# The last quantised layer of a one-core transformer block: clipping after the turn instead of before it, with work moved between VectorE and ScalarE

### What is the reference?

```python
x = x + _L1_xattn_ref(_layernorm(x, axis=-1), ctx_1024, ctx_1024, mask_BxS_bk1)
x = x + _L1_ffn_ref(_layernorm(x, axis=-1), L1_ffn_weight_int8, L1_ffn_weight_scale, L1_ffn_bias)

def _L1_ffn_ref(x, weight_int8, weight_scale, bias):
    x2 = x.reshape(-1, K)
    x_scale = jnp.maximum(jnp.abs(x2).max() / 127.0, EPS)          # one scale for all 16 x 112 tokens
    x_int8 = jnp.clip(jnp.round(x2 / x_scale), -128, 127).astype(jnp.int8)
    acc_i32 = jax.lax.dot_general(x_int8, weight_int8.T, ...)      # 256 x 256
    out = acc_i32.astype(jnp.float32) * x_scale * weight_scale.T
    return (out + bias).reshape(B, S, -1)
```

### What was edited?

- The integers are no longer clipped before they are rounded. They are rounded alone, turned, and clipped by VectorE in the copy out of the bank (clip_turned); ScalarE had made that copy without clipping (xi_out).
- VectorE writes two of four ratios in each group, also in the last one, where it had written all four; ScalarE writes the others.
- out_scale (128x2) is written by ScalarE instead of GpSimd. GpSimd writes a tile that nothing reads (behind).
- ScalarE centres the last sequence too; VectorE had done that one. The first of the two Sqrt instructions moves ahead of the last four centrings on ScalarE.
- TensorE turns the integers of the last group ahead of the products of the group before, and the first answers ahead of the last products; the idle transposes become 58, 6 and 4 from 66, 10 and 9.

The declarations of semaphores are left out of the diff.

```diff
@@ -622,7 +621,7 @@
 
             return FFN_PIECE if not is_slot(s) else EXPERT_PIECE + 2 * (s - FIRST_SLOT)
 
-        VECTOR_RATIOS = (2, 2, 2, GB)
+        VECTOR_RATIOS = (2, 2, 2, 2)
 
 
         @block.sync
@@ -863,10 +862,9 @@
 
             eng.wait_ge(scale_step, 2)
             eng.partition_all_reduce(abs_all[:, :], abs_row[:, :], P, bass.bass_isa.ReduceOp.max).then_inc(all_max, 1)
-            eng.wait_ge(late_loaded, 16 * 3)
-            eng.wait_ge(scale_step, 4)
-            eng.tensor_scalar(out_scale[:, :], ws_col[:, :], x_scale[:, 0:1], None, ALU.mult) \
-               .then_inc(out_scale_ready, 1)
+
+            eng.wait_ge(abs_zeroed, 2)
+            eng.tensor_scalar(behind[:, :], ident[:, 0:KT], 1.0, None, ALU.mult)
 
 
         @block.scalar
@@ -1154,33 +1152,31 @@
                     normalise_group(t // GB + 1, t % GB)
                 if t >= 5:
                     centre(t - 5)
-            attn_out(B - 1)
-            for t in range(B - 5, B - 1):
-                centre(t)
-            eng.wait_ge(abs_zeroed, 2)
-            for cols in (slice(0, B - 4), slice(B - 4, B)):
+            def last_root(cols):
+
                 eng.wait_ge(norm4.step, min(2 * cols.stop + 1, 2 * B))
                 eng.activation(norm4.var[:, cols], norm4.moments[:, cols, 1], ACT.Sqrt, bias=eps_col[0:S, 0:1]) \
                    .then_inc(root_ready, 1)
 
+            attn_out(B - 1)
+            centre(B - 5)
+            eng.wait_ge(abs_zeroed, 2)
+            last_root(slice(0, B - 4))
+            for t in range(B - 4, B):
+                centre(t)
+            last_root(slice(B - 4, B))
+
 
             def ratios(i):
 
                 if i >= 2:
-                    eng.wait_ge(clip_ready, i - 1)
+                    eng.wait_ge(rounded_ready, i - 1)
                 for j in range(VECTOR_RATIOS[i], GB):
                     b = GB * i + j
                     o = eng.activation(ratio[i % 2][:, j * D:(j + 1) * D], x_all[:, b, :], ACT.Identity,
                                        scale=ratio_scale[:, b:b + 1], bias=ratio_shift[:, b:b + 1])
                 o.then_inc(ratio_ready, 1)
 
-            def xi_out(i):
-                eng.wait_ge(xi_turned, i + 1)
-                if i >= 2:
-                    eng.wait_ge(acc_ready, KT * (i - 1))
-                eng.activation(xi_t[i % 2][:, :, :], bank_b[i % 2][:, 0:KT * GT]
-                               .rearrange("p (k t) -> p k t", k=KT), ACT.Copy).then_inc(xi_t_ready, 1)
-
             def answers_out(i):
 
                 for part in (slice(0, GT),) if i < NG - 1 else (slice(0, 2 * S), slice(2 * S, GT)):
@@ -1193,16 +1189,12 @@
             ratios(0)
             ratios(1)
             ratios(2)
-            xi_out(0)
-            xi_out(1)
+            eng.wait_ge(late_loaded, 16 * 3)
+            eng.activation(out_scale[:, :], ws_col[:, :], ACT.Copy, scale=x_scale[:, 0:1]).then_inc(out_scale_ready, 1)
+            ratios(3)
             eng.wait_ge(out_scale_ready, 1)
-            eng.wait_ge(late_loaded, 16 * 3)
-            answers_out(0)
-            xi_out(2)
-            answers_out(1)
-            xi_out(NG - 1)
-            answers_out(NG - 2)
-            answers_out(NG - 1)
+            for i in range(NG):
+                answers_out(i)
 
 
         @block.vector
@@ -1725,8 +1717,7 @@
 
             def largest_rest(t):
 
-                if t < B - 1:
-                    eng.wait_ge(centred_ready, t + 1)
+                eng.wait_ge(centred_ready, t + 1)
                 eng.tensor_reduce(extreme[:, t:t + 1], centred[t % CENTRED], AX.X, ALU.max, apply_absolute_value=True) \
                    .then_inc(extreme_step, 1)
 
@@ -1786,13 +1777,8 @@
             eng.wait_ge(x2_added, B)
             norm_stats(norm4, B - 1, B - 1)
             last_moments(B - 1)
-            eng.wait_ge(extreme_step, B - CENTRED)
-            eng.wait_ge(norm4.step, 2 * B)
-            eng.tensor_scalar(centred[(B - 1) % CENTRED], x_all[:, B - 1, :], norm4.moments[:, B - 1, 0:1], None,
-                              ALU.subtract).then_inc(last_centred, 1)
             largest_rest(B - 3)
             largest_rest(B - 2)
-            eng.wait_ge(last_centred, 1)
             largest_rest(B - 1)
             eng.wait_ge(root_ready, 2)
             eng.reciprocal(norm4.rstd, norm4.var[:, :]).then_inc(norm4.step, 1)
@@ -1826,16 +1812,22 @@
 
             def quantise(i):
 
-                if VECTOR_RATIOS[i] < GB:
-                    eng.wait_ge(ratio_ready, i + 1)
+                eng.wait_ge(ratio_ready, i + 1)
                 eng.wait_ge(own_ratio_ready, sum(VECTOR_RATIOS[:i + 1]))
-                eng.tensor_scalar(ratio[i % 2][:, :], ratio[i % 2][:, :], QMAX, -QMAX - 1.0, ALU.min, ALU.max) \
-                   .then_inc(clipped, 1)
-                eng.wait_ge(clipped, i + 1)
                 if i >= 3:
                     eng.wait_ge(xi_turned, i - 2)
                 eng.tensor_scalar(xi[i % 3][:, :, :].rearrange("s g d -> s (g d)"), ratio[i % 2][:, :],
-                                  ROUND_MAGIC, ROUND_MAGIC, ALU.add, ALU.subtract).then_inc(clip_ready, 1)
+                                  ROUND_MAGIC, ROUND_MAGIC, ALU.add, ALU.subtract).then_inc(rounded_ready, 1)
+
+
+            def clip_turned(i):
+
+                eng.wait_ge(xi_turned, i + 1)
+                if i >= 2:
+                    eng.wait_ge(acc_ready, KT * (i - 1))
+                eng.tensor_scalar(xi_t[i % 2][:, :, :], bank_b[i % 2][:, 0:KT * GT]
+                                  .rearrange("p (k t) -> p k t", k=KT), QMAX, -QMAX - 1.0, ALU.min, ALU.max) \
+                   .then_inc(xi_t_ready, 1)
 
             def add_answers(i):
 
@@ -1849,10 +1841,16 @@
             eng.wait_ge(scale_step, 6)
             own_ratios(0)
             own_ratios(1)
-            for i in range(NG):
-                quantise(i)
-                if i + 2 < NG:
-                    own_ratios(i + 2)
+            quantise(0)
+            own_ratios(2)
+            quantise(1)
+            clip_turned(0)
+            own_ratios(3)
+            quantise(2)
+            clip_turned(1)
+            quantise(3)
+            clip_turned(2)
+            clip_turned(3)
             for i in range(NG):
                 add_answers(i)
 
@@ -2304,12 +2302,12 @@
                 for _ in range(times):
                     eng.transpose(GROUP_BANKS[0][:, 0:P], ident[:, :], ident[:, :])
 
-            turn_identity(66)
+            turn_identity(58)
 
             def turn_integers(i):
                 if i == 0:
                     eng.wait_ge(ident_b_ready, 1)
-                eng.wait_ge(clip_ready, i + 1)
+                eng.wait_ge(rounded_ready, i + 1)
                 if i >= 2:
                     eng.wait_ge(xi_t_ready, i - 1)
                 for a in range(KT * GB):
@@ -2342,19 +2340,19 @@
                                               out_t[i][:, k, a * S:(a + 1) * S], ident[:, :])
                     m.then_inc(out_turned, 1)
 
-            for i in range(NG):
-                turn_integers(i)
-                if i == 0:
-                    turn_identity(10)
-                if i >= 1:
-                    products(i - 1)
-                if i == 1:
-                    turn_identity(9)
-                if i >= 2:
-                    turn_answers(i - 2)
-            products(NG - 1)
-            turn_answers(NG - 2)
-            turn_answers(NG - 1)
+            turn_integers(0)
+            turn_identity(6)
+            turn_integers(1)
+            products(0)
+            turn_identity(4)
+            turn_integers(2)
+            products(1)
+            turn_integers(3)
+            products(2)
+            turn_answers(0)
+            products(3)
+            for i in range(1, NG):
+                turn_answers(i)
 
 
 # ---- launch: one core; numpy only lays the arrays out ----
```

More of the change, by code:

```diff
@@ L167, in build_program @@
         out_scale = sb("out_scale", [P, KT])
+        behind = sb("behind", [P, KT])
         abs_row = sb("abs_row", [P, 1])
@@ L343, in build_program @@
         centred_ready = sem("centred_ready")
-        last_centred = sem("last_centred")
         root_step = sem("root_step")
@@ L375, in build_program @@
         ratio_ready = sem("ratio_ready")
-        clip_ready = sem("clip_ready")
+        rounded_ready = sem("rounded_ready")
         own_ratio_ready = sem("own_ratio_ready")
-        clipped = sem("clipped")
         xi_turned = sem("xi_turned")
```

### What did one profiled run look like?

One profiled execution on the slowest core, in us unless ns is written; L12 is line 12 of the kernel. 1 busy time (PEld: TensorE's weight loads), 2 busy tenths in 40 slices (PEclk: granted clock), 3 DMA queues, 4 the chain that ended last, 5 costly groups with the idle time before them and its releaser, 6 DMA issues.

```text
span 912.6 us, 19767 instructions
## 1 busy us (share of the span) xinstructions
PE 896.5 (98%) x6741; PEld 791.6 (87%) x6741; DVE 595.6 (65%) x1604; ACT 538.1 (59%) x1286; POOL 262.9 (29%) x354
## 2 busy tenths in 40 slices
PE   8899999999999999999999999999999999999997
PEld 7788888998888898889888888987898999998776
DVE  7688666667666667665766666666774666438767
ACT  4665655566555655655566555566572555456875
POOL 1443343333433343442443343244000000033200
PEclk9999999999999999999999999999999999999999
DMA  9402000000000000000000000000252043345522
GB/s 280 141 3 111 1 24 18 6 17 5 22 0 22 17 5 17 5 22 17 5 17 5 17 22 5 1 6 7 104 181 87 1 136 130 110 144 172 171 69 81
DMA packets 29629, 50.24 MB, mean 55 GB/s; under 512 B 2976, under 2 KB 24240, under 8 KB 27808
## 3 DMA queue, kind: packets, MB, share of 16 engines
q1 hardware_dynamic: 28048, 45.97, 16.2%
q0 software_dynamic: 1536, 3.67, 1.3%
HBM read 41.37 MB, written 8.26 MB: 54 GB/s over the span
## 4 chain that ended last, share of the span: by engine, by line
PE 89%; DVE 6%; issue 2%; ACT 1%; DMA 0%; POOL 0%; DVEq 0%
PE bank L1921 28%; PE bank L1950 10%; PE bank L1969 9%; PE bank L2078 8%; PE bank L1935 8%; PE bank L2174 8%; PE bank L1990 5%; PE bank L1894 4%; PE bank L2279 2%; PE bank L2261 2%; PE bank L2138 1%; PE bank L1867 1%; DVE neg_max L1347 1%; PE bank L2268 1%; PE bank L1903 1%
## 5 line engine op out<-in xcount | busy, mean ns | idle before, releaser
L806 POOL TENSOR_TENSOR probs<-probs,row_rcp 112x375 f32<-112x375 f32 x256 | 209.4, 842 | 385.8 <-DVE row_rcp L1353 384.5
L932 ACT ACTIVATE probs<-bank,neg_max 112x375 f32<-112x375 f32 x256 | 144.5, 570 | 57.2 <-DVE neg_max L1347 57.1
L1950 PE MATMUL bank<-ident,probs 112*125 112x112 f32 x768 | 129.0, 277 | 1.8 <-DVE probs_t L1358 1.8
L1950 PEld LDWEIGHTS bank<-ident,probs 112*125 112x125 f32 x768 | 113.5, 187 | 18.5 <-issue 3.5
L1347 DVE TENSOR_REDUCE neg_max<-bank 112x1 f32<-112x375 f32 x256 | 123.3, 539 | 8.8 <-PE bank L1935 8.7
L1358 DVE COPY probs_t<-bank 125x336 f32<-125x336 f32 x128 | 64.8, 507 | 60.8 <-PE bank L1950 56.7
L904 ACT ACTIVATE k_parts<-bank 128x376 fp32r<-128x376 f32 x128 | 62.1, 485 | 68.5 <-PE bank L1921 68.5
L1921 PE MATMUL bank<-ctx_hi,down_hi 128*128 128x376 f32 x256 | 96.3, 376 | 2.9 <-DVE q_parts L1334 1.8
L907 ACT ACTIVATE v<-bank 125x512 f32<-125x512 f32 x96 | 57.5, 599 | 63.0 <-PE bank L1921 63.0
L1338 DVE TENSOR_TENSOR k_parts<-bank,k_parts 128x376 fp32r<-128x376 f32 x128 | 69.8, 547 | 31.0 <-ACT k_parts L904 29.7
L1969 PEld LDWEIGHTS bank<-probs_t,v 125*64 125x64 f32 x1536 | 74.0, 137 | 16.3 <-issue 16.1
(11 more groups left out here) (245 smaller groups left out, 1999.3 us busy)
## 6 DMA issues: line engine op xcount, KB each, us to landing
ctx_raw<-in_ctx_t SPq DMA_DIRECT2D x16, 375.0 KB, 3.4
stage<-in_ffn_up SPq DMA_DIRECT2D x5, 1024.0 KB, 5.8
stage<-in_ffn_down SPq DMA_DIRECT2D x5, 1024.0 KB, 6.9
ring_late<-in_ctx_t SPq DMA_DIRECT2D x10, 375.0 KB, 5.9
ring_late<-in_ctx_n SPq DMA_DIRECT2D x10, 375.0 KB
routed<-xn SPq DMA_DIRECT2D x1, 2240.0 KB, 9.8
rows_in<-routed SPq DMA_DIRECT2D x5, 448.0 KB, 6.2
answers<-y_rows SPq DMA_DIRECT2D x10, 224.0 KB, 2.6
```

The lines of the kernel that those rows point to most:

```text
L806: eng.tensor_tensor(probs[s][:, :], probs[s][:, :], row_rcp[:, s:s + 1].broadcast_to([S, C]), ALU.mult).then_inc(probs_ready, 1)
L932: eng.activation(probs[r][:, :], SCORE_BANKS[i][0:S, 0:C], ACT.Exp, bias=neg_max[:, r:r + 1], accum_out=row_sum[:, r:r + 1]).then_inc(exp_ ...
L1950: t = eng.transpose(turn_bank(i, project)[0:CJ, j * S:(j + 1) * S], probs[QUAD * v + i][:, j * CJ:(j + 1) * CJ], ident[0:S, 0:S])
```

### What were the times without the change?

| | before |
|---|---|
| median of 3 runs | 914.81 us (913.82 to 915.85) |
| the profiled execution: its time | 914.61 us |
| the profiled execution: its span | 912.6 us |
| PE busy | 896.5 us (98%) |
| VectorE (DVE) busy | 595.6 us (65%) |
| ScalarE (ACT) busy | 538.1 us (59%) |
| last matmul of the second attention ends | 888.2 us of the span |
| first instruction of the ratios starts | 893.22 us |
| last addition of x ends | 909.20 us |

### Faster or slower?

New time over old: 0.9977, so close to no change.

The changed kernel takes 912.80 us (median of 7 runs, 911.11 to 913.49) against 915.75 us before (median of 7 runs, 913.82 to 915.85, the three quoted above among them). The ratio on record is 0.9977, 95% interval 0.9968 to 0.9987: faster by 0.23%, between 0.13% and 0.32%, which is about 2.1 us. The two medians lie 2.95 us (0.32%) apart, as the executions of each kernel spread over 2.0 and 2.4 us. The interval holds the 0.2% that the prediction named as its bound, so the runs show a gain, but not on which side of that bound it lies.

What follows compares the result with a forecast made beforehand. VectorE was taken to bound the kernel's tail. -0.35 us before the scale is known and -1.75 us from the ratios on sum to -2.1 us, giving 912.8 us, range 911.8 to 914.2 us.

Steps and rivals of the forecast that it cites:

- moving the outputs' scale off GpSimd: From the ratios on: the new work of GpSimd and out_scale, now written by ScalarE, was said to lie off the path.
- the last centring: Before the scale is known: VectorE loses the centring of the last sequence, 0.35 us on the path, counted as -0.35 us.
- The price of the copy: Clipping copy of 128x896 out of a bank on VectorE: 0.62 us at the fast pace, given 3 in 4, or 1.08 us.
- The slow case: Copy at 1.08 us: -0.45 us from the ratios on instead of -1.75, -0.8 in all, kernel about 914.0 us.
- From the first ratio to the last two additions: With copies of 0.62 us, the last group's additions start at 906.15 instead of 907.92 us, counted as -1.75 us.
- The new order on TensorE: New order of products and turns in the tail: first addition starts 1.1 us earlier, the second 1.5 us.
- The risk that the early Sqrt puts a table load on the path: Centrings behind the early Sqrt pay a 1.28 us table load; with the copy at 1.08 us, about 915.7 us; slower 0.05.

### Why was the prediction right, and where a step of it was too short?

It was right in the time (912.8 us forecast, 912.80 measured), in the direction and in its main mechanism: VectorE bounds the tail before, and the clip is cheaper in the copy out of the bank. One of its steps failed, that moving the outputs' scale off GpSimd is worth nothing, and one term, the last centring, was too small. That the time was met to the hundredth is luck: the forecast was 2.1 us below a median of 914.81 us, the kernel before came to 915.75 us over seven runs, and single executions spread over 2 us. The size is borne out by the profiled tails, 2.26 us shorter, and by the ratio, about 2.1 us.

The main cause of the gain is that the clip left the path from the ratios to the turn and came back inside a copy of 0.62 us on VectorE. With the clip put back before the rounding, and ScalarE copying again, the stretch from the first ratio to the last two additions went from 12.89 to 15.26 us (before the change: 14.70), and the time from 0.9977 of before to 1.001 (interval 1.000 to 1.002). Of these 2.37 us, 1.46 had come about when the second group's integers were turned, on VectorE; the other 0.91 came on ScalarE.

That VectorE bounds the tail is only half true of the changed kernel. The chain that ended last runs over VectorE for the first two groups and then for 6.5 us over TensorE, and both engines have next to no gap there. A slower copy on VectorE still costs time at once (next point), so VectorE is not off the path.

- **The price of the copy, 0.62 us at the fast pace or 1.08 us at the slow one.** Right, and it was the term to ask about: 128x896 of bf16 out of the bank took 0.621 us. With the same elements taken in steps of 4 bytes, so that no two in a row are neighbours, it took 1.147 us, and the stretch grew by 1.52 us, more than four fifths of the 1.81 us that the change won there. The Trainium skill, "VectorE: DVE Perf Modes", section "What auto-detection actually checks", asks for 16-bit tensors with a step of plus or minus one for its mode 2×_1P, the one of the faster modes that does not ask for SBUF; these two runs agree, 0.62 against 1.15 us. The slow case had been put at -0.45 us in that stretch; it would have been -0.29 (14.41 against 14.70).
- **From the first ratio to the last two additions, -1.75 us.** Measured -1.81. The four pairs of additions start 1.14, 1.54, 1.80 and 1.81 us earlier, counted from the first ratio; the prediction had 1.1 and 1.5 for the first two. The forecast had laid out each engine's queue instruction by instruction. The change of VectorE's busy time, 595.6 to 593.9 us over the span, would have told nothing about where the time is saved.
- **The last centring off VectorE, -0.35 us.** The mechanism was right, the size too small. The stretch from the last addition into x_all to the first ratio went from 4.99 to 4.54 us, so it measured -0.45 us, and with the centring put back on VectorE the stretch was 4.99 us again. The term missed the wait around the instruction. From the start of the last moments to that of the maxima it was 0.56 us and is now 0.10: VectorE waits for the moments before it centres (0.29 us from start to start), and that wait goes with the centring.
- **The outputs' scale (out_scale, written by GpSimd before and by ScalarE now) lies off the path.** This holds for out_scale as ScalarE writes it now: it is there at 896.87, and its first reader starts at 898.09. It fails for the move from GpSimd, which was taken to be worth nothing, though the sum did not suffer. In the kernel before ScalarE was itself busy until shortly before the scale was there, and waited 0.65 us for it, off the path. Once VectorE makes the copies, ScalarE could begin with the products 4.6 us after the first ratio, and GpSimd's scale comes at 6.9 us. With the scale put back on GpSimd the stretch was 13.97 us instead of 12.89, so 1.08 us of the gain hang on a move that the prediction took for idle. The sum was still right since it had laid the new order out without that wait: it had the first additions 1.1 us earlier, where with GpSimd's scale they start only 0.07 us earlier than before (9.35 against 9.42 us after the first ratio).
- **The new order on TensorE lets the additions start earlier.** It is a small part: with the old order alone put back the stretch from the first ratio on was 13.28 us, so the order is worth 0.39 us, where the clip's place is worth 2.37.
- **The risk that the early Sqrt puts a table load on the path.** It did not come: the load of 1.28 us ran from 887.48 to 888.76, while VectorE was still at the second attention, and the centrings behind it needed no other table.

The parts don't add up, and should not: the clip's place (2.37 us), the scale (1.08) and the order (0.39) make 3.84 us where the whole change made 1.81 in that stretch. Each was measured as what it costs to take it back while the others stay. Putting the clip back costs more than the change won, because ScalarE then has the copies of 0.9 us in its queue among the ways out of the products, and the last group's integers wait 1.0 us for it. What the clip's move would give alone, in the kernel before, was not measured; nor was the share of the last group's two ratios that went to ScalarE, nor that of the fewer idle transposes.

In the whole time the gain is 0.13% to 0.32%, and its size can't be told closer from times. In the profiled executions the tail is 2.26 us shorter, while the part ahead of it, unchanged but for the place of one Sqrt and its table load on ScalarE, was 0.73 us longer; kernels in which that part is the same to the instruction differ by up to 2.1 us in it.

### What carries over to other kernels?

An elementwise step can ride on a copy out of a bank that has to be made anyway: here a clip of 0.69 us on VectorE and a copy of about 0.9 us on ScalarE became one pass of 0.62 us on VectorE. That holds for 2-byte values with both sides contiguous: check the order of the elements, as the same copy took 0.62, 1.15 and 4.14 us by it. When an engine off the path is relieved, ask at once what it will reach earlier and who is not ready yet: a wait that cost nothing before (the scale from GpSimd) was worth 1.08 us after. Where repeats of the unchanged part differ by 2 us, read changes of 0.4 us from stretches of the trace that begin and end at named instructions.

### What did the runs show of the hardware that was not expected?

- A VectorE copy of 896 bf16 values out of a bank in pairs whose two elements lie 896 bytes apart on both sides took 4.14 us, 4.6 ns an element, against 1.15 us with steps of 4 bytes. The Trainium skill, "SBUF — State Buffer", section "Door 1: The DMA port swizzle", gives SBUF lines of 16 bytes and PSUM lines of 8, and says that in SBUF each access that crosses to a new line pays a penalty. The two runs agree in that the far steps are the slower ones; they don't tell which side set the pace.
- With that copy TensorE stood 3.49 us without work; its granted clock, 1.00 before, was 0.78 on average in the 4 us that hold this gap and 0.50 in the 5 us behind them (1.2 GHz instead of 2.4), and the four products right after the gap took 1.68 us instead of 0.92. In the changed kernel, where TensorE was never idle so long in the tail, it stayed at 1.00 from 890 to 909 us.
- GpSimd's next instruction after its reduction over the partitions started 6.9 to 7.6 us after the reduction's row ended in every kernel here, though nothing that it waited for was late: 6.91 us in the changed kernel for one that reads only a constant tile. The reduction's own row is 0.38 us, and VectorE works on its result 0.03 us later; what fills the rest the trace doesn't say.
